# Node part of a graph network kernel, tile by tile: W3 less its mean, the next z ahead of a u, x for the end loaded in halves behind its store

## What was changed

The weights of z have the mean of each column over the 512 rows of upper W3 taken off, so that raw x can be turned and multiplied and rstd applied to the product: `z = rstd * (x @ (W3 - mean)) + agg`. The centred W3 is made once in the edge part (four f32 matmuls with a matrix of 1/512, a subtraction on VectorE, a store to DRAM). z is now made tile by tile in rows (`product` into banks 0 and 1), its mish is taken in rows, and u is turned by TensorE and split; agg is no longer turned. One VectorE operation for each tile is new (`zb`), and the moving side of the z product has 512 columns instead of 500. y is made three units behind z instead of five, the loop runs two blocks fewer outside, x for the end is loaded in halves of a block behind the store of the same half, and stores go in halves too. In the middle stretch the statistics of the first four tiles of x move from ahead of row_y into the short iterations, and only two tiles are turned there, without being normalised.

```diff
+        zb = sb("zb", [P, 2, D])
+        mish = sb("mish", [P, 2, D])
+        uTh = sb("uTh", [128, 2, KD, P], f32r)
+        uTl = sb("uTl", [128, 2, KD, P], f32r)
...
+        centred = sums_by_time.rearrange("h n -> (h n)")[0:D * D].rearrange("(p k n) -> p k n", p=128, k=KD)
+        node_pieces = [(centred, W3ah[:, :, :], W3al[:, :, :]), (W4v, W4h[:, :, :], W4l[:, :, :])]
...
-        LOOP = (4, NN - 4)
+        LOOP = (2, NN - 4)
         PRE = S
+        TURNED_FIRST = 2
...
+            sp.wait_ge(s["split_lo"], PIECE_LO[3])
+            sp.dma_start(staging[1], W3av).then_inc(s[STAGED[1]], 16)
...
+            sp.wait_ge(s["centred_made"], 1)
+            sp.dma_start(centred, zsum[:, :, :]).then_inc(s["centred_out"], 16)
...
+            def x_again(j, b, h):
+
+                w, done = slice(2 * h, 2 * h + 2), s[OB_IN[b][h]]
+                sp.dma_start(ob[SPLIT:P, b, w], x_rows[j, SPLIT:P, w]).then_inc(done, 16)
+                sp.dma_start(ob[0:SPLIT, b, w], x_rows[j, 0:SPLIT, w]).then_inc(done, 16)
...
+                    if has(j, 0, -2 * S):
+                        if has(j, 0, -S):
+                            sp.wait_ge(s["o_added"], S * (j - 2) + 2 * h + 2)
+                            store(j - 2, b, slice(2 * h, 2 * h + 2))
+                        else:
+                            for w in (2 * h, 2 * h + 1):
+                                sp.wait_ge(s["yx_done"], S * (j - 2) + w + 1)
+                                store(j - 2, b, w)
+                    if has(j, 0, 0):
+                        if has(j, 0, -2 * S):
+                            sp.wait_ge(s["stored"], 64 * j - (96 if h == 0 else 64))
+                        else:
+                            sp.wait_ge(s["an_max"], NC)
+                        x_again(j, b, h)
...
+                    if has(j, q, -2):
+                        act.wait_ge(s["t_up"], n - 1)
+                        if has(j, q, -4):
+
+                            act.wait_ge(s["y_up"], n - 3)
+                        nc.scalar.activation(uTh[:, k], turned_of(4), ACT.Copy).then_inc(s["ut_hi"], 1)
...
+                    if has(j, q, 1):
+                        x_norm(*slot(b, q, 1), n + 1)
+                    if isinstance(j, int) and j == 1 and q == 0:
+                        checked_steps()
                     if has(j, q, 0):
-                        act.wait_ge(s["nz_up"], n + 1)
+                        act.wait_ge(s["z_done"], n + 1)
                         if has(j, q, -2):
 
                             act.wait_ge(s["u_done"], n - 1)
-                        nc.scalar.activation(mish[:, k, :], banks[q][:, 0:R], ACT.Exp).then_inc(s["ne_done"], 1)
-                    if has_x(j, q, 4):
-                        c, w = slot(b, q, 4)
-                        x_high(c, w, n + 5)
-                    if has(j, q, 0):
+                        nc.scalar.activation(mish[:, k, :], zb[:, k, :], ACT.Exp).then_inc(s["ne_done"], 1)
...
+            dve.wait_ge(s["mean_up"], 1)
+            nc.vector.tensor_tensor(zsum[:, :, :], zsum[:, :, :], banks[4][:, :].unsqueeze(1).to_broadcast([128, KD, D]),
+                                    ALU.subtract).then_inc(s["centred_made"], 1)
...
-            for h in range(2):
-                dve.wait_ge(s[X_IN[0][h]], 32)
-                for q in (2 * h, 2 * h + 1):
-                    nc.vector.bn_stats(stats[:, q, 0, :], xraw[:, 0, q, :]).then_inc(s["xs_done"], 1)
-            dve.wait_ge(s["xs_done"], S)
-            for q in range(S):
-                nc.vector.bn_aggr(mv[:, q, 0, :], stats[:, q, 0, :]).then_inc(s["xv_done"], 1)
...
+                    if has(j, q, -2):
+                        dve.wait_ge(s["ut_hi"], n - 1)
+                        nc.vector.tensor_tensor(uTl[:, k], turned_of(4), uTh[:, k].bitcast(f32), ALU.subtract).then_inc(s["ut_lo"], 1)
...
+                        dve.wait_ge(s["p_up"], n + 1)
+                        if q == 0:
+                            wait_apart(dve, s[AGG_IN[b]], loads_by_parity(j, b))
+                        if not has_x(j, q, 0):
+                            dve.wait_ge(s["pre_rstd"], 4)
+                        else:
+                            wait_apart(dve, s["ln_rstd"], n - 3)
+                        g = (q + 1) % S
+                        nc.vector.scalar_tensor_tensor(zb[:, k, :], banks[k][0:P, :], rstd[:, g, 0:1], agg[:, b, q, :], ALU.mult,
+                                                       ALU.add).then_inc(s["z_done"], 1)
+                    if has(j, q, -1):
+                        dve.wait_ge(s["nr_done"], n)
+                        nc.vector.scalar_tensor_tensor(zb[:, 1 - k, :], mish[:, 1 - k, :], 1.0, zb[:, 1 - k, :], ALU.subtract, ALU.mult,
+                                                       reverse0=True).then_inc(s["u_done"], 1)
...
+            for k in range(KD):
+                op = nc.tensor.matmul(banks[4][:, :], mean_of[:, :], zsum[:, k, :], start=(k == 0), stop=(k == KD - 1))
+            op.then_inc(s["mean_up"], 1)
...
-            def update1(b, m):
-
-                cols = slice(m * 128, (m + 1) * 128)
-                for t in range(S):
-                    nc.tensor.matmul(banks[m][:, t * P:(t + 1) * P], agg[:, b, t, cols], ident[0:P, 0:P], start=(t == 0),
-                                     stop=False, is_transpose=True)
-                passes = [(l[:, k, cols], r[:, k, :]) for k in range(KD) for l, r in ((W3ah, xTh[b]), (W3ah, xTl[b]), (W3al, xTh[b]))]
-                for n, (l, r) in enumerate(passes):
-                    op = nc.tensor.matmul(banks[m][:, 0:R], l, r, start=False, stop=(n == len(passes) - 1))
-                op.then_inc(s["nz_up"], 1)
...
+                        product(banks[k][0:P, :],
+                                [((xTh[:, k, c], xTl[:, k, c]), (W3ah[:, c, :], W3al[:, c, :])) for c in range(KD)],
+                                s["p_up"])
...
+                    if has(j, q, -3):
+                        pe.wait_ge(s["ut_lo"], n - 2)
+                        if has(j, q, -5):
+
+                            pe.wait_ge(s["y_added"], n - 4)
+                        product(banks[6 - k][0:P, :],
+                                [((uTh[:, 1 - k, c], uTl[:, 1 - k, c]), (W4h[:, c, :], W4l[:, c, :])) for c in range(KD)],
+                                s["y_up"])
+                    if has(j, q, -1):
+                        pe.wait_ge(s["u_done"], n)
+                        if has(j, q, -2):
+
+                            pe.wait_ge(s["ut_lo"], n - 1)
+                        turn_tile(4, zb[:, 1 - k, :], "t_up")
...
```

More of the change, by code:

```diff
@@ L218, in gnn_ffn_kernel @@
         sb = sb_in(nodes_low)
-        uTh = sb("uTh", [128, 2, KD, R], f32r)
-        uTl = sb("uTl", [128, 2, KD, R], f32r)
+        zb = sb("zb", [P, 2, D])
+        mish = sb("mish", [P, 2, D])
+        uTh = sb("uTh", [128, 2, KD, P], f32r)
+        uTl = sb("uTl", [128, 2, KD, P], f32r)
+        yb = sb("yb", [P, S, D])
+        xnb = sb("xnb", [P, S, D])
         nodes_low.close()
@@ L232, in gnn_ffn_kernel @@
         steps_in = sb("steps_in", [3 * H + 5, D])
[L233 to L236, removed]
+        xTh = sb("xTh", [128, 2, KD, P], f32r)
+        xTl = sb("xTl", [128, 2, KD, P], f32r)
         steps_lhs = sb("steps_lhs", [3 * H + 5, 2, S, P + 1], f32r)
+        nodes_high.close()
+        nodes_sums = region("nodes_sums", 124096)
+        sb = sb_in(nodes_sums)
         steps_rhs = sb("steps_rhs", [3 * H + 5, D], f32r)
         agg = sb("agg", [P, 2, S, D])
[L240 to L243, removed]
         ob = sb("ob", [P, 2, S, D])
-        nodes_high.close()
+        nodes_sums.close()
         staged_nodes = region("staged_nodes", 69632)
@@ L426, in run_nodes @@
         def run_nodes(eng, nodes):
-            for j in range(-1, LOOP[0]):
+            for j in range(LOOP[0]):
                 nodes(j, j % 2)
@@ L431, in run_nodes @@
                 nodes(j + 1, 1)
-            for j in range(LOOP[1], NN + 3):
+            for j in range(LOOP[1], NN + 2):
                 nodes(j, j % 2)
@@ L520, in _ @@
             sp.wait_ge(s["groups_up"], NT * NE)
+            sp.wait_ge(s["centred_out"], 16)
             for n in range(2):
@@ L612, in nodes @@
             def nodes(j, b):
[L613 to L638, removed]
                 for h in range(2):
@@ L642, in nodes @@
                         sp.wait_ge(s["xnb_done"], S * j + 2 * h + 2)
-                        sp.wait_ge(s["xt_up"], S * j + 2 * h + 2)
                         x_load(j + 2, b, h)
+                    if h == 0 and has(j, 0, 0) and has(j, 0, S):
+                        if has(j, 0, -S):
+                            sp.wait_ge(s["z_done"], S * j)
+                        agg_load(j + 1, 1 - b)
                     if isinstance(j, int) and j == 0 and h == 1:
                         steps_out()
+                    if isinstance(j, int) and j == 1 and h == 0:
+                        checked_steps()
                     if h == 0 and has(j, 0, -S):
```

(138 more changed lines are left out.)

174 lines of the change are left out of this document (61 added, 113 removed).

## The program it belongs to

```python
def mish(x): return x * tanh(softplus(x))
# part 1: message passing
xn       = LN(x)
h        = mish(concat([xn[src], xn[dst], edge_attr]) @ W1 + b1)
messages = mish(h @ W2 + b2)
agg      = segment_sum(messages, dst, num_segments=10000)
u        = mish(concat([xn, agg]) @ W3 + b3)
y        = xn + u @ W4 + b4
x        = x + LN(y) * gamma + beta
# part 2: LN(x) as one sequence of 10000 times; RK4 of dy/dt = MLP(y) (hidden 32), started from its row 0
x        = x + ode_rows(LN(x)[None])[0]
```

## Baseline

| | us |
|---|---|
| measured, median of 3 | 1223.69 |
| profiled execution, its own time | 1225.09 |
| span of the profile | 1223.4 |
| TensorE (PE) busy | 1135.5 (93%) |
| VectorE (DVE) busy | 823.9 (67%) |
| ScalarE (ACT) busy | 852.6 (70%) |
| GpSimd (POOL) busy | 617.9 (51%) |
| edge part, about | 0 to 578 |
| middle stretch, about | 578 to 674 |
| node part, about | 674 to 1223 |
| timeline: PE product for row 0 (L1880) starts, lasts | 584.79, 6.25 |
| timeline: DVE bn_stats of x rows (L1445), second pair starts, wait before it for the load | 591.09, 4.12 |
| timeline: DVE row_y (L1462), which reads the product for row 0, starts | 594.97 |
| one f32 product of 500 columns in one pass (L1949), PE | 0.84 |
| four turns of a tile, PE (L2003, 1188.81) | 0.43 |
| mean of one in the node part, ACT: mish L1094, L1100, L1103, L1106 | 0.59, 0.71, 0.72, 0.62 |
| the same: ACT uTh L1118, xTh L1028, yb L1122, xraw L1111, steps_lhs L1131 | 0.62, 0.59, 0.80, 0.80, 1.10 |
| the same: DVE u L1665, xTl L1518, uTl L1683, yb L1678, ob L1696, bn_stats L1680, steps_lhs L1714 | 0.68, 0.68, 0.68, 0.66, 0.66, 0.69, 1.06 |

### Profiler output for the unedited kernel

The page is one execution under the profiler, slowest core; times in us unless marked ns, Lnnn a source line. Parts: engine busy times, 40 slices in busy tenths (PEclk is TensorE's granted clock), DMA queues, the critical chain, the costliest instruction groups (busy, mean ns, idle before and its releaser), DMA issues.

```text
span 1223.4 us, 18890 instructions
## 1 busy us (share of the span) xinstructions
PE 1135.5 (93%) x5343; PEld 912.1 (75%) x5343; DVE 823.9 (67%) x1646; ACT 852.6 (70%) x1376; POOL 617.9 (51%) x737
## 2 busy tenths in 40 slices
PE   0869999999999999999669899999999999999996
PEld 0758888888888888877424688888888888888884
DVE  3547767677675776556538677777777777777767
ACT  2567778577685877655338687887878888778772
POOL 5430523415234141202100467877877878778776
PEclk9979999999999999999669999999999999999999
DMA  8798423324243341141630455566676556566424
GB/s 227 242 335 309 94 50 77 82 53 93 39 87 70 64 92 25 26 118 26 132 79 1 135 139 142 142 170 162 169 181 162 141 156 175 158 179 178 124 77 139
DMA packets 86283, 154.42 MB, mean 126 GB/s; under 512 B 45592, under 2 KB 48862, under 8 KB 78605
## 3 DMA queue, kind: packets, MB, share of 16 engines
q1 hardware_dynamic: 51676, 122.96, 36.4%
q0 software_dynamic: 34560, 30.90, 12.5%
HBM read 100.68 MB, written 52.97 MB: 126 GB/s over the span
## 4 chain that ended last, share of the span: by engine, by line
PE 87%; DVE 5%; ACT 3%; issue 2%; POOL 2%; DMA 2%; SPq 0%; DVEq 0%; POOLq 0%; ACTq 0%
PE bank L1725 34%; PE bank L1767 18%; PE bank L2007 18%; PE bank L1729 6%; PE bank L2003 3%; PE bank L2059 1%; PE bank L1958 1%; PE bank L1949 1%; POOL rows L705 1%; DMA rows<-in_x_dram,dst_cur 1%; PE bank L1793 1%; DMA xraw<-in_x_dram 1%; PE bank L1854 1%; PE bank L1794 1%; DVE e_stats L1175 1%
## 5 line engine op out<-in xcount | busy, mean ns | idle before, releaser
L715 POOL DMA_INDIRECT message_sums<-zsum,sum_row_i x36 | 74.0, 2055 | 202.6 <-DMA message_sums<-zsum,sum_row_i 150.7
L1767 PE MATMUL bank<-fTh,W1h 128*128 128x500 f32 x360 | 139.7, 388 | 1.6 <-DVE fTl L1200 1.6
L1725 PE MATMUL bank<-W4h,uTh 128*125 128x512 f32 x320 | 132.2, 413 | 0.0
L2007 PE MATMUL bank<-xTh,W3ah 128*128 128x500 f32 x320 | 131.3, 410 | 0.0
L808 POOL TENSOR_TENSOR xnb<-xraw,b_bc 125x512 f32<-125x512 f32 x80 | 103.9, 1298 | 51.8 <-DVE Pex L1562 51.8
L1725 PE MATMUL bank<-W4h,uTl 128*125 128x512 f32 x320 | 126.3, 395 | 0.0
L1725 PE MATMUL bank<-W4l,uTh 128*125 128x512 f32 x320 | 126.1, 394 | 0.0
L2007 PE MATMUL bank<-xTh,W3al 128*128 128x500 f32 x320 | 125.8, 393 | 0.0
L2007 PE MATMUL bank<-xTl,W3ah 128*128 128x500 f32 x320 | 125.1, 391 | 0.0
L1767 PE MATMUL bank<-fTh,W1l 128*128 128x500 f32 x320 | 124.7, 390 | 0.0
L1767 PE MATMUL bank<-fTl,W1h 128*128 128x500 f32 x320 | 124.4, 389 | 0.0
(11 more groups left out here) (292 smaller groups left out, 3206.6 us busy)
## 6 DMA issues: line engine op xcount, KB each, us to landing
message_sums<-b_bc SPq DMA_DIRECT2D x20, 1024.0 KB, 10.6
xraw<-in_x_dram SPq DMA_DIRECT2D x40, 448.0 KB
agg<-message_sums SPq DMA_DIRECT2D x20, 896.0 KB
ob<-in_x_dram SPq DMA_DIRECT2D x20, 896.0 KB
out_dram<-ob SPq DMA_DIRECT2D x19, 896.0 KB
steps_in<-sums_by_time SPq DMA_DIRECT2D x60, 62.5 KB
attr<-in_edge_attr_dram SPq DMA_DIRECT2D x20, 125.0 KB
drow_i<-in_dst_dram SPq DMA_DIRECT2D x10, 244.1 KB
```

The lines of the kernel that those rows point to most:

```text
L715: nc.gpsimd.indirect_dma_start(message_sums[:, :], bass.IndirectOffsetOnAxis(ap=(sum_row_last if last else sum_row_i)[:, q:q + 1], axis=0) ...
L1725: op = nc.tensor.matmul(to, l, r, start=(m == 0), stop=(m == len(passes) - 1))
L1767: op = nc.tensor.matmul(banks[m][:, 0:R], l, r, start=(n == 0), stop=(n == len(passes) - 1))
L2007: op = nc.tensor.matmul(banks[m][:, 0:R], l, r, start=False, stop=(n == len(passes) - 1))
```

## Timing with the edit

Change in run time: +17.3%.

The changed kernel took 1436.84 us (median of 4 runs, 1434.34 to 1437.75) and the kernel before 1223.95 us beside it. The ratio is 1.173, with a 95% interval from 1.172 to 1.175. That is 213 us more, over 200 us above the forecast.

A forecast was written before the change was run, and what follows sets the result against it. The prediction took TensorE to bound the kernel where the change acts. Its terms, 5 - 5 - 6 - 4 + 4 = -6 us, led to 1218.5 us, with a range from 1207 to 1231.

The forecast's parts named there:

- TensorE bounds the kernel: From 760 to 1160 us TensorE is busy all 400 us, at 33 matmuls and 6.60 us a unit; the change keeps 33.
- the busy time of VectorE (5.5 us): The new operation (0.7 us) brings VectorE from 4.8 to 5.5 us of a unit, under TensorE's 6.67.
- The z product widened from 500 to 512 columns: Over 80 tiles the wider z product takes 2.79 instead of 2.72 us each, about +5 us.
- In the edge part the mean of W3: In the edge part four f32 matmuls of 0.85 us join a busy TensorE, with a little waiting: +4 us.
- In the middle stretch row_y: In the middle stretch row_y stands behind statistics of x, from 595.0 us, although its product ended at 591.0: -4 us.
- At the start of the node part: Between 674.8 and 705.2 us work is some 23 us; the first y can follow after three units: -5 us.
- At the end -6 us: From last z product (1192.0) to last y (1213.0), about 12 us is needed; allowing stalls, -6 us.
- a loop between ScalarE and VectorE: Each unit's z-to-next-z loop takes 6.8 instead of 6.67 us, kernel 1229 us; slower by over 0.2% had chance 0.23.
- The sum, -6 us: Over the whole kernel, 5 - 5 - 6 - 4 + 4 = -6 us.

## Afterwards

### Why the prediction was wrong

The forecast was 1218.5 us, a little faster; the kernel took 1436.8.

**The main cause: a small load came too late, behind a wait that the change moved three units later and behind a large load that it put in between.** `steps_in` holds the hidden sums of a block (197 KB), of which ScalarE and VectorE make steps_lhs, the input of TensorE's steps product, whose result VectorE adds to `ob`. Its loads stand in the issuing queue behind the load of x, which waits for xnb (x plus b4, for y). The change makes xnb one unit behind its tile's z instead of two ahead, and it moved the load of agg (1,000 KB) from ahead of both to between them. ScalarE then waited 6.9 us for steps_in in every block of the middle (109.8 us in 16 waits), which it had never done before, and all other engines waited behind it. With only these loads moved ahead of the loads of x, the changed kernel took 1314.3 instead of 1436.8 us. With only these loads moved behind the later load of x, the kernel before took 1311.4 instead of about 1223.7 us. That the place of this load is the cause is shown both ways; how much of it is the wait and how much the load of agg no run parted. The traces hint at both: the load's last piece was issued 10.8 us ahead of its use before and at about the time of its use after, and it then landed 6.9 us later with agg ahead of it, against 2.6 us without.

**The second cause: TensorE waited for an add of the same unit.** The steps product of a unit needs the ob add of the tile before; the change moved that add one unit later and to the end of VectorE's unit. With the add moved ahead of the statistics as well, the kernel took 1266.1 us, so this was worth 48 us with the load early, and 24 us (1412.9 us) with the load late.

**The step that failed** is the one that carried the whole sum: TensorE bounds the kernel, it has 33 matmuls a unit before and after, and the busy time of VectorE (5.5 us) fits into a unit of 6.67 us, so the middle costs 5 us more. It compared amounts of work and put waiting in the middle at nothing. Nothing in it asked at which unit each wait is met and each transfer issued, though the diff changed the lag of almost every operation. TensorE was 100% busy from 760 to 1160 us before and 77% after.

Point by point:

- *The z product widened from 500 to 512 columns costs +5 us over 80 tiles.* Right in kind and close in size: a unit without a gap takes 6.69 us instead of 6.60, which is 7 us over 80 tiles.
- *In the edge part the mean of W3 costs +4 us.* Right: ScalarE's first step of the last block's sums (573.72 before) came at 578.13, 4.4 us later.
- *In the middle stretch row_y (row 0 of y, from which the ODE starts) no longer waits for the statistics of x, -4 us.* Right, and a little more: row_y started at 593.89 instead of 594.97 in spite of those 4.4 us, a gain of 5.5 us, and the first z product behind the scans started 1.2 us earlier (673.57 instead of 674.80).
- *At the start of the node part the first y follows z after three units, -5 us.* The first y did come earlier in the changed kernel, at 695.25 instead of 704.99 us, and by 711 us it had done nine products of z and y, the kernel before eight. (Five z products stood between 674.8 us and that first y, not four as the forecast had it.) But the lead was lost by 760 us: 19.8 products against 23. The same queue was at fault: the store of the hidden sums and the first steps_in loads also stood behind the waits for xnb. With all of these loads and stores issued ahead, and the ob add ahead as well (1253.4 us), the count at 760 us was 23 again, level with the kernel before, so the loss went and the gain did not come.
- *At the end -6 us.* Only a part of this came. The forecast looked at the time from the last z product to the last y, and that did shrink: 21.0 us before, 17.1 in the changed kernel, 13.3 with those three repairs (1253.4 us). But what follows the last y grew from 10.4 to 13.6 and 16.2 us, as the ob add now comes five units behind y instead of two, and five steps products instead of three follow the last y. From the end of the last z product to the end of the kernel it was 31.4 us before, 30.7 in the changed kernel and 29.5 with the repairs.
- *The strongest way to the other side was a loop between ScalarE and VectorE, 6.8 us a unit and 1229 us.* It named no transfer and no order within a unit, and was far too small. Its sum is off as well: the steps that it lists make 6.1 us with z counted once, not 6.3. What remains with all three repairs may hold some of it: 1253.4 us is 30 us above the kernel before. Of these about 7 are the wider product. The steady part takes 6.98 us a unit (1,892 matmuls in 400 us), which is 0.29 us a unit over the 6.69 of one without a gap, or 23 us over 80 tiles. TensorE is idle for 0.21 of that. The trace shows the gaps mainly once a block, at the steps product, which starts only when VectorE has ended steps_lhs; the change moved that operation from the unit before into the unit of its use. No run took that wait away, so its share is read from the trace and not measured.
- *The sum, -6 us, and the forecast of 1218.5 us* do not quite agree: 1223.7 less 6 is 1217.7. This made no difference to the outcome.

The lower clock was a consequence. From 760 to 1160 us the granted clock was 0.86 in the changed kernel, 0.97 with the loads moved and 1.00 with the add moved too. TensorE stood idle for 5.5 us ahead of the turns at 1041.1 us and for another 2.9 us behind them; from 1046.0 to 1049.5 us the granted clock was 0.50, which is 1.2 GHz (0.63 to 0.79 us for a matmul instead of 0.39), and the twelve of that product took 4.62 instead of 2.80 us. The clock came back without any edit to TensorE's own code, so this part of the loss is inside the two causes and not beside them.

### What to carry to other kernels

When a change moves an operation by a unit or more, list who waits for it, the queue that issues transfers above all, and then everything behind that wait in the same program: here xnb freed a buffer for x, and the load that paid was another one. Do the same for what the change puts in between two transfers of one queue. For each pair of producer and consumer in a unit loop write down the unit and the place within it before and after; a dependence that crossed a unit boundary and now lies inside one unit can be a wait, however low the busy shares are. A small transfer with a near deadline belongs ahead of large ones, and ahead of waits that it does not need.

### What the runs showed of the hardware

A VectorE operation became slower when its operands changed. The operation that makes u read one input from a bank (PSUM) before and took 0.65 to 0.68 us in all 80 cases; now it reads mish and zb, both in SBUF, and in the kernel with the steps_in loads first and the ob add ahead (1266.1 us) it took 0.68 to 1.79 us, with a median of 0.96. The steps_lhs subtraction, with both inputs in SBUF before and after, had a median of 1.06 us before, 1.93 in the changed kernel and 1.36 in that of 1266.1 us; in the slow cases it starts while GpSimd is in a long operation. Two neighbours from the timelines of VectorE and GpSimd in the kernel of 1266.1 us:

```profile
1027.94 1.69 DVE L1691 SCALAR_TENSOR_TENSOR zb<-mish,zb 125x512 f32<-125x512 f32 x1
```

```profile
1027.77 1.31 POOL L820 TENSOR_TENSOR yb<-yb,gamma_bc 125x512 f32<-125x512 f32 x1
1029.26 1.54 POOL L826 TENSOR_TENSOR ob<-ob,yb 125x512 f32<-125x512 f32 x1 [0.17 <-POOL yb L820]
```

GpSimd's operation runs from 1027.77 to 1029.08, and VectorE's, begun at 1027.94, ends at 1029.63: 0.55 us after it, close to its whole normal length of 0.68. The Trainium skill, page "SBUF — State Buffer", section "SBUF: two separate sides", says that a VectorE operation with two SBUF inputs and a GpSimd operation that reads SBUF share a pair of ports as an exclusive lock, held for the whole instruction. The lengths here agree with it, and no run isolated it. It may be more than a trifle: in the unit at 1013.1 us of that kernel u took 1.70 us and steps_lhs 1.35, together 1.3 us over their lengths before, and the gap of TensorE at the steps product right behind them was 0.98 us.
